# Six more idle TensorE products between the key weight's products and the query weight's

**Profile.** How to read it: one execution, slowest core, us unless ns; L and a number is a source line. 1 busy time by engine, 2 the same in 40 slices (tenths; PEclk the granted TensorE clock), 3 DMA queues, 4 the chain that set the end, 5 groups by cost and what they waited for, 6 DMA issues and landing times.

```text
span 149.2 us, 2018 instructions; the slowest of 8 cores (145.7 to 149.2 us)
## 1 busy us (share of the span) xinstructions
PE 127.5 (85%) x749; PEld 75.2 (50%) x749; DVE 112.4 (75%) x126; ACT 90.8 (61%) x139; POOL 41.3 (28%) x59
## 2 busy tenths in 40 slices
PE   1997759999986898575879786998999999999990
PEld 0345649999834567332434332563445444445440
DVE  4100893559799999999999999899999979694000
ACT  0004300312746997699999999998995976704621
POOL 7000320201607049005440518500750270200000
PEclk9999985579999999999999999999999999999999
DMA  4999999999968089104400009103443708579403
GB/s 94 209 256 308 326 284 336 223 282 349 331 238 288 30 210 304 48 2 153 133 0 0 0 0 128 26 0 60 91 82 72 149 21 171 107 133 317 126 0 141
DMA packets 22855, 22.49 MB, mean 151 GB/s; under 512 B 16366, under 2 KB 16750, under 8 KB 21950
## 3 DMA queue, kind: packets, MB, share of 16 engines
q1 hardware_dynamic: 22846, 22.37, 56.4%
HBM read 16.37 MB, written 2.10 MB: 124 GB/s over the span
## 4 chain that ended last, share of the span: by engine, by line
PE 47%; ACT 30%; DMA 9%; SPq 4%; DVE 4%; issue 4%
PE attn_ps L896 10%; PE fc_ps L856 9%; DMA x<-in_WqN 9%; PE proj_ps L896 8%; ACT hid L576 5%; ACT fc_ps L564 5%; PE fc_ps L762 5%; ACT wpT L492 4%; PE fc_ps L774 3%; ACT wfcT L492 3%; PE proj_ps L782 2%; PE turn_ps L725 2%; PE attn_ps L794 2%; ACT x L526 2%; ACT xqT L492 2%
## 5 line engine op out<-in xcount | busy, mean ns | idle before, releaser
L856 PE MATMUL fc_ps<-wfcT,xqT 128*128 128x512 bf16 x128 | 30.1, 379 | 3.8 <-ACT wfcT L492 1.9
L856 PEld LDWEIGHTS fc_ps<-wfcT,xqT 128*128 128x128 bf16 x128 | 11.9, 98 | 19.3 <-ACT wfcT L492 2.4
L1072 DVE SCALAR_TENSOR_TENSOR q_raw<-w_in,q_mid 128x2048 bf16<-128x2048 f32 x8 | 18.3, 2285 | 0.2
L576 ACT ACTIVATE hid<-fc_ps 128x1024 f32<-128x1024 f32 x16 | 16.2, 1021 | 2.8 <-PE fc_ps L856 2.8
L1095 DVE SCALAR_TENSOR_TENSOR h_val<-hid,h_val 128x2048 bf16<-128x2048 f32 x7 | 16.0, 2285 | 2.5 <-POOL h_val L345 2.5
L1047 DVE TENSOR_REDUCE q_top<-w_in 128x64 f32<-128x2048 f32 x7 | 15.9, 2278 | 2.5 <-DMA w_in<-in_w_fc 2.5
L564 ACT ACTIVATE fc_ps<-bfc 128x1024 f32<-128x1024 f32 x16 | 16.3, 1027 | 0.2
L896 PE MATMUL proj_ps<-wpT,hqT 128*128 128x512 bf16 x68 | 16.1, 379 | 0.0
L896 PE MATMUL attn_ps<-wpT,hqT 128*128 128x512 bf16 x68 | 15.9, 379 | 0.0
L1088 DVE TENSOR_REDUCE h_top<-hid 128x64 f32<-128x2048 f32 x7 | 15.9, 2279 | 0.0
L813 PE MATMUL attn_ps<-identb 128*128 128x512 bf16 x38 | 11.5, 451 | 4.7 <-DVE identb L1206 3.0
(11 more groups left out here) (102 smaller groups left out, 209.1 us busy)
## 6 DMA issues: line engine op xcount, KB each, us to landing
w_in<-in_w_proj SPq DMA_DIRECT2D x4, 1024.0 KB, 8.8
w_in<-in_w_fc SPq DMA_DIRECT2D x3, 1024.0 KB, 20.1
xin<-in_x SPq DMA_DIRECT2D x2, 1024.0 KB, 16.7
out<-x SPq DMA_DIRECT2D x8, 256.0 KB, 4.3
w_in<-in_w_fc SPq DMA_DIRECT2D x4, 256.0 KB, 7.8
hid<-in_WkT SPq DMA_DIRECT2D x1, 1024.0 KB, 8.4
x<-in_WqN SPq DMA_DIRECT2D x1, 1024.0 KB, 13.7
x<-in_WvT SPq DMA_DIRECT2D x1, 1024.0 KB, 19.7
```

The source lines that it names most:

```text
L576: nc.scalar.activation(hid[T % HID_RING][:, u * HALF:(u + 1) * HALF], fc_ps[u][:, :], ACT.Gelu, scale=UNSCALE).then_inc(staged, 1)
L856: mm = nc.tensor.matmul(fc_ps[u][:, j * E:(j + 1) * E], xqT[:, T, c, :], wfcT[:, c, cols], start=False, stop=(c == KC - 1), skip_group_che ...
L1072: nc.vector.scalar_tensor_tensor(out=q_raw[:, 0:blocks * BLK].rearrange("p (b j) -> p b j", j=BLK), in0=src, scalar=SHRINK, in1=mid[:, :, ...
```

**Timings so far.**

| | us |
|---|---|
| median of 3 runs (lowest, highest) | 152.58 (151.11, 153.05) |
| the profiled execution, device time | 150.96 |
| its span on the slowest core, core 3 | 149.2 |
| TensorE busy in it | 127.5 (85%) |

**Reference program.**

```python
x = x + cross_attention(layernorm(x), ctx, mask)   # one head, E = 512, 77 keys
x = x + lowprec_ffn(layernorm(x))                  # 512 -> 2048 -> gelu -> 512
# cross_attention
q = xn @ Wq.T + bq;  k = ctx @ Wk.T + bk;  v = ctx @ Wv.T + bv
attn = softmax(where(mask == 0, -inf, q @ k.T / sqrt(512)))
out = (attn @ v) @ Wo.T + bo
# lowprec_ffn: both operands of both products are rounded to 3 mantissa bits
# with one exponent per 32 elements along the contracted dimension
```

**Change tried.**

```diff
@@ -910,6 +910,7 @@
             warm(2)
             job("k", 3)
             warm(2)
+            warm(6)
             job("keys", 0)
             job("xT0", 1)
             job("xT0", 2)
```

**Outcome.** The edit cost 1.4% of the run time.

The kernel with the six products takes 154.12 us, median of 21 runs (152.23 to 158.01), beside 152.29 us (149.97 to 156.84, 21 runs) of the kernel before. The ratio is 1.0145, with a 95% interval of 1.0106 to 1.0185; it is taken over the executions outside a slower state of the chip that both kernels meet at times, while the medians are over all. The kernel is slower by a percent and a half, where a gain of 2.2% was forecast. The profiled execution took 152.56 us, where that of before took 150.96.

The account below looks back on a forecast made before the run. The slowest core sets the time, held back by TensorE's clock falling after its wait for the query weight. 152.6 - 3.5 (lead of the undisturbed core) + 0.1 (idle products) = 149.2 us, range 147.6 to 152.6 us.

Parts of the forecast that it names:

- the idle time before the query weight's products makes the clock fall: TensorE's wait for the query weight: 1.73 us or more idle on seven cores halves the clock; 32 products take 6.89 us.
- one such core keeps the time where it was: One core whose clock still falls gives the gain back, time near 152.5 us; chance a quarter to a third.
- the products themselves hide in the wait: Before the query weight's products: six idle products take about 1.3 us, hidden by the wait, costing 0 to 0.1 us.
- its lead is kept: From the query weight's products to the end: the undisturbed core's lead, 3.61 us at eight later products, remains 3.5 us.
- the sum: Whole kernel: 152.6 - 3.5 + 0.1 = 149.2 us.
- Cores that all run ahead may also meet in their loads, for some tenths: Loads on cores that all run early: they may collide, costing some tenths of a us.
- all eight cores must hold, since the slowest is the time: Whole kernel: the clock has to hold on every core for the gain, as the slowest core sets the time.
- The forecast's strongest way to a slower kernel: Clock falls inside the idle products: six take 2.6 us, overrun the wait by 0.9 us, about 153.5 us.
- The size of the gain, 2.2%: Whole kernel: from 152.6 to 149.2 us; chance of faster by over 2% 0.52.

**Why the prediction was wrong.**

The main cause of the measured loss: the six products do keep TensorE's clock up where they stand, the engines then ask for the third quarter of w_fc some 4 us earlier, that load still lands at 34 to 36 us on one core of each pair, the chain behind it leaves TensorE idle for 2.5 us near 42 us on the slowest core, and its clock falls a second time, to 1.2 GHz, from about 47 to 57 us. Three cores of the profiled execution show such a fall between 35 and 57 us, and all three are among the four that end last. With eight more idle products in that one gap, and nothing else, the same kernel took 150.20 us beside 153.50 us of the kernel before, ratio 0.980 (0.974 to 0.986), where without them it took 154.12 us beside 152.29 us, ratio 1.0145 (1.011 to 1.0185). One core of each of the two kernels starts the work behind the gap at the same time, at 44.02 and 43.91 us, and the scores of the second group at 53.09 us where the gap was filled and at 55.07 us where the clock fell. Of the 21 executions of the changed kernel one was profiled; of the others the spans and mean clocks are known, and they fit: the slowest core had 0.966 or less in all of them.

- That the idle time before the query weight's products makes the clock fall, and that six products prevent it: right on seven cores of eight. These took 3.80 us for the 32 products in place of 5.8 to 7.1, and centred their keys up to 5.0 us earlier. One core, with 1.57 us of idleness left, fell as before. The forecast had said that one such core keeps the time where it was; it ended at 149.2 us, and a core that had held here and fell later was slower still, 150.8 us.
- That the products themselves hide in the wait: right. They take 1.3 us, and left the slowest core 0.64 us of idleness, where the same core had 1.81 us before. What is left of the wait differs from core to core, 0 to 1.57 us in this execution.
- That each core whose clock holds keeps the lead of the undisturbed one, 3.5 us, to its end ("its lead is kept"): the step that failed. The 3.5 us in the sum were read from the one core of the kernel before whose clock held, and that core's third quarter of w_fc had landed at 32.7 us, just before VectorE turned to it at 32.9 us. On other cores it landed as late as 35.5 us, which cost nothing only because they were late too. Half of the lead went there (5.0 us ahead at the keys, 2.5 us at the next weight's transposes), and then 4.8 us in the stretch with the second fall, so that the scores of the second group came 2.3 us later than before and the end 1.6 us later.
- "Cores that all run ahead may also meet in their loads, for some tenths": right in kind, wrong in size. The waits were 1.9 to 3.4 us on four cores. With 30 idle products in place of the six, so that the query weight's products start 4.4 us later but at full speed, the waits were 1.04 us at most and the kernel took 152.25 us beside 153.19, ratio 0.998: no loss, and no gain.
- That all eight cores must hold, since the slowest is the time: right, and it is why four cores that ended at 144.3 to 145.2 us were worth nothing. The forecast's strongest way to a slower kernel, a fall of the clock inside the six products, gave 153.5 us, near the measured 154.12 us by luck: on the slowest core the eight idle products there, two old and six new, took 1.89 us in all, which is full speed.
- The size of the gain, 2.2%: about that much came once the later gap was filled too, ratio 0.980. That the two agree is partly luck, for the late load still cost time there (one core that waited 2.47 us ended at 147.0 us, its neighbour without a wait at 145.1 us), and the slowest core was one whose clock had been low from 12 to 22 us.

That the idle gap and not the late load alone made the loss is also shown by cores that waited 2.95 and 3.53 us for the load in the kernel with six idle products before the output weight's products and eight in the gap: they kept a clock of 1.00 through 55 us and ended at 147.3 and 147.1 us. The same later products without the six took 153.73 us beside 153.50, in five runs, too few for an interval: so the filling alone hardly gains, though this is shown less firmly. A load late enough does cost alone; in that kernel one core waited 4.79 us, had full clock from 22 to 60 us, and lost 3.4 us against an undisturbed one in the stretch with its late loads. Why one core of a pair gets its load 3 to 4 us after the other stays open; asking for 1 MB of other data 8 us later did not bring it earlier (32.3 to 36.0 us).

**What to carry to other kernels.**

When work is sped up early in a kernel, look up when each later load lands, not only what waits for it now: a load that nobody waits for may have no slack left once the engines come earlier. A core that happened to run undisturbed is a model for the others only if its transfers are theirs too; compare landing times core by core, and neighbours above all. And where idle products guard the clock, the gap to be guarded moves with the schedule: after one is closed, find the next.

**What the runs showed of the hardware.**

- Cores of a pair do not get their loads alike: in the profiled execution the even cores had the third quarter at 34.1 to 35.6 us and the odd ones at 31.1 to 31.6 us, with the same program. With the second group's rows asked for later, both cores of one pair had it late (36.0 and 35.3 us).
- The clock stays low long after the idleness: on the slowest core of the kernel before, TensorE was recorded busy through each 2 us stretch from 22 to 30 us and the granted clock was 0.50 in all of them; on core 2 of the changed kernel, 0.50 from 48 to 56 us.
- Nearly the same idle time does or does not bring the fall: on core 1 of the changed kernel 1.54 us before the 32 products left the clock at 1.00, and on core 6 1.57 us brought it down. With both later gaps filled as well, 1.12 us brought it down on one core. Which it will be can't be read from the gap alone.
- A fall late in the stage is cheap: cores 5 and 7 of the changed kernel had 0.66 from 55 to 60 us and still ended at 145.0 and 144.3 us.
